# All score and maximum products as 64-row pairs, two steps in one burst

## The edit

Each score term becomes a pair of 64-row products, one in each half of the array and each for its own 128 keys; for that the low queries are loaded into `qb` as well, and the row maximum moves to a buffer of its own, `mb`, stored at rows 0 and 64 and multiplied by a tile of ones. `score_low` is gone. The loop takes two steps at a time: maximum and score products of two steps, then the value products of both. Scores run two steps ahead of the values (LEAD), DVE's splits one (VLEAD), the maxima ten products ahead (OFF). ACT's order follows.

```diff
-LEAD = 3
-VLEAD = 2
+LEAD = 2
+VLEAD = 1
...
-OFF = 8
+OFF = 10
...
-                sp.dma_start(kb[0:DK, a, QW:N], dk_lo[r, QW:N]).then_inc(set_in[a], 16)
+                sp.dma_start(kb[0:DK, a, :], dk_lo[r, :]).then_inc(set_in[a], 16)
+                sp.dma_start(qb[0:DK, a, :], q_lo[r, :]).then_inc(set_in[a], 16)
...
-                sp.dma_start(qb[0:1, a, :].rearrange("o (t p) -> o t p", t=T), mrow[:, a, :]
-                             ).then_inc(mrow_in[a], 16)
+                for row in (0, DK):
+                    sp.dma_start(mb[row:row + 1, a, :].rearrange("o (t p) -> o t p", t=T), mrow[:, a, :]
+                                 ).then_inc(mrow_in[a], 16)
...
+            nc.gpsimd.memset(mb[:, :, :], 0.0).then_inc(pads, 1)
+            nc.gpsimd.memset(one, 1.0).then_inc(pads, 1)
...
-                for j in range(PS):
+                for j in range(0, PS, 2):
                     g = 2 * MXH * p + AHEAD + j
+                    ahead = not (last and j + LEAD >= PS)
                     if j - 1 in TURN and g <= HEADS_MAX:
                         relu(g - 1)
-                    if j not in TURN and g < HEADS_MAX:
+                    if g < HEADS_MAX:
                         relu(g)
-                    if j % STEPS == STEPS - 1:
-                        copy_o(j // STEPS, p)
-                    if p < PAIRS - 1 or j + LEAD < PS:
+                    if ahead:
                         exp(j + LEAD, p)
+                    if j + 1 not in TURN and g + 1 < HEADS_MAX:
+                        relu(g + 1)
+                    if ahead:
+                        exp(j + LEAD + 1, p)
+                    if (j + 1) % STEPS == STEPS - 1:
+                        copy_o((j + 1) // STEPS, p)
...
-                for i in range(2):
-                    kt = slice((2 * k + i) * P, (2 * k + i + 1) * P)
-                    o = ps[:, 2 * (s % 2) + i, :]
-                    last = nc.tensor.matmul(o, ka[:, a, kt], qa[:, a, q], start=(k < 2), stop=False,
-                                            skip_group_check=True)
-                    if k < 2:
-                        last = nc.tensor.matmul(o, kb[:, a, kt], qb[:, a, q], start=False, stop=True,
-                                                skip_group_check=True)
+                terms = [(ka, (qa, qb)), (ka, (qb, qa)), (kb, (qa, qb))]
                 if k < 2:
-                    last.then_inc(scores, 1)
-
-            def score_low(s):
-
-                s_ = s % PS
-                a, b, k = s_ // HS, s_ % HS // STEPS, s_ % STEPS
-                if k < 2:
-                    return
-                q = slice(b * QW, (b + 1) * QW)
-                for i, (rows, moving) in enumerate(((slice(0, DK), qa), (slice(DK, P), qb))):
-                    last = nc.tensor.matmul(ps[:, 2 * (s % 2) + i, :], kb[rows, a, (2 * k + i) * P:(2 * k + i + 1) * P],
-                                            moving[rows, a, q], start=False, stop=True, skip_group_check=True)
+                    terms.append((None, (mb, mb)))
+                for n, (keys, moving) in enumerate(terms):
+                    for i, rows in enumerate((slice(0, DK), slice(DK, P))):
+                        kt = slice((2 * k + i) * P, (2 * k + i + 1) * P)
+                        last = nc.tensor.matmul(ps[:, 2 * (s % 2) + i, :],
+                                                keys[rows, a, kt] if keys is not None else one[rows, :],
+                                                moving[i][rows, a, q], start=(k < 2 and n == 0),
+                                                stop=(n == len(terms) - 1), skip_group_check=True)
                 last.then_inc(scores, 1)
...
-                for j in range(PS):
+                for j in range(0, PS, 2):
                     ahead = not (last and j + LEAD >= PS)
-                    turn = j in TURN and not (last and j == TURN[1])
+                    turn = j + 1 in TURN and not (last and j + 1 == TURN[1])
+                    late = j - 1 in TURN
                     g = 2 * MXH * p + AHEAD + j
 
                     def maxima(g):
@@ -1168,22 +1163,21 @@
                         if g <= HEADS_MAX:
                             base(g - 1)
 
-                    edge = j % STEPS == 0
-                    if not edge:
-                        weigh(j, 0, p)
-                    if j - 1 in TURN:
-                        maxima(g - 1)
+                    maxima(g - 1 if late else g)
                     if ahead:
                         score(j + LEAD, p)
-                    if j not in TURN:
+                    if late:
                         maxima(g)
                     if ahead:
-                        score_low(j + LEAD)
-                    if edge:
-                        weigh(j, 0, p)
+                        score(j + LEAD + 1, p)
+                    if j + 1 not in TURN:
+                        maxima(g + 1)
+                    weigh(j, 0, p)
                     weigh(j, 1, p)
                     if turn:
-                        turn_max(2 * p + TURN.index(j) + 1)
+                        turn_max(2 * p + TURN.index(j + 1) + 1)
+                    weigh(j + 1, 0, p)
+                    weigh(j + 1, 1, p)
 
             pe.wait_ge(wo_split, 3)
             for i in range(UNITS // 2):
```

More of the change, by code:

```diff
@@ L51 @@
 QK_STORES = (32, 48)
-M_LOADS, SET_LOADS = 80, 112
+M_LOADS, SET_LOADS = 80, 128
 def macaron_kernel(nc, y, wq_t, wk_t, wv_t, wo_t, bq, bk, bv, bo, w_gate, w_up, w_down, out):
@@ L142, in macaron_kernel @@
         mk = C(N, F16)
+        mb = C(2 * N, F16)
+        one = C(P, F16)
         vs_ = C(2 * T * VW, F16)
@@ L163, in macaron_kernel @@
         qa, ka = halves(qa), halves(ka)
-        qb, kb = halves(qb), halves(kb)
+        qb, kb, mb = halves(qb), halves(kb), halves(mb)
         mq, mk = halves(mq), halves(mk)
@@ L315, in _ @@
                 store_v(0, s)
-            sp.wait_ge(pads, 3)
+            sp.wait_ge(pads, 2)
             load_set(0, 0)
@@ L1096, in score @@
                     pe.wait_ge(set_in[a], SET_LOADS * n)
-                    pe.wait_ge(mrow_in[a], 16 * n)
+                    pe.wait_ge(mrow_in[a], 32 * n)
                 if s >= 2:
@@ L1153, in _ @@
                         score(s, 0)
-                        score_low(s)
                 diff(g)
```

## The program it belongs to

```python
att = einsum('bhqd,bhkd->bhqk', q, k) * scale      # 16 heads, 2048 x 2048
att = softmax(att, axis=-1)
out = einsum('bhqk,bhkd->bhqd', att, v)
x = x + 0.5 * ffn(layernorm(x))
x = x + attn(layernorm(x))
x = x + 0.5 * ffn(layernorm(x))
```

## The kernel as it stood

| what | value |
|---|---|
| median of 3 runs | 1333.49 us (1331.53 to 1336.57) |
| profiled execution, its own time | 1336.37 us |
| its span; mean granted TensorE clock | 1334.6 us; 0.957 |
| PE busy; weight loads (PEld) busy | 1192.7 us (89%); 648.7 us (49%) |
| DVE, ACT, POOL busy | 1133.6 (85%), 960.5 (72%), 664.0 us (50%) |
| PE's share of the chain that ended last | 77% |

### One profiled run, no edit

The page is one execution under the profiler, slowest core; times in us unless marked ns, Lnnn a source line. Parts: engine busy times, 40 slices in busy tenths (PEclk is TensorE's granted clock), DMA queues, the critical chain, the costliest instruction groups (busy, mean ns, idle before and its releaser), DMA issues.

```text
span 1334.6 us, 32634 instructions
## 1 busy us (share of the span) xinstructions
PE 1192.7 (89%) x12699; PEld 648.7 (49%) x12699; DVE 1133.6 (85%) x2110; ACT 960.5 (72%) x1264; POOL 664.0 (50%) x880
## 2 busy tenths in 40 slices
PE   3557677699999999999999999999999999998665
PEld 1345222255555555555555555555555555567544
DVE  7996897588888889898988989898988989874896
ACT  2223776588888888888888888888888888767431
POOL 1461004045556555555555555555555555793164
PEclk8796989799999999999999999999999999999887
DMA  3000866704040404304040412314040312000000
GB/s 113 0 1 5 314 264 228 185 6 94 2 94 3 94 12 84 81 15 94 2 95 2 94 48 49 67 29 95 2 95 16 80 31 42 2 1 2 1 13 20
DMA packets 63833, 82.62 MB, mean 62 GB/s; under 512 B 38272, under 2 KB 47424, under 8 KB 63680
## 3 DMA queue, kind: packets, MB, share of 16 engines
q1 hardware_dynamic: 63680, 80.53, 24.1%
HBM read 53.11 MB, written 27.33 MB: 60 GB/s over the span
## 4 chain that ended last, share of the span: by engine, by line
PE 77%; DVE 14%; issue 4%; ACT 2%; DMA 1%; POOL 1%; SPq 1%; POOLq 0%; DVEq 0%; ACTq 0%
PE ps L1139 22%; PE ps L1104 17%; PE ps L1052 12%; PE ps L1143 9%; PE ps L1120 7%; PE ps L1107 4%; DVE arena L690 2%; DVE arena L859 1%; DVE arena L695 1%; DVE arena L686 1%; PE ps L1080 1%; DVE arena L692 1%; DVE arena L685 1%; PE ps L1062 1%; DVE arena L825 1%
## 5 line engine op out<-in xcount | busy, mean ns | idle before, releaser
L441 POOL TENSOR_TENSOR arena<-arena 128x256 f16<-128x256 f32 (+1 forms) x512 | 405.4, 793 | 437.1 <-ACT arena L585 435.5
L844 DVE TENSOR_TENSOR arena<-arena 128x768 f16<-128x768 f32 (+1 forms) x512 | 537.4, 1050 | 19.2 <-ACT arena L585 17.6
L585 ACT ACTIVATE arena<-ps 128x1024 f32<-128x1024 f32 x512 | 522.8, 1023 | 16.2 <-PE ps L1120 10.6
L1139 PEld LDWEIGHTS ps<-arena 128*128 128x128 bf16 x4096 | 358.7, 97 | 187.4 <-issue 185.1
L825 DVE CUSTOM_DVE_ANT_0 arena<-ps,arena 128x512 f32<-128x512 f32 x512 | 352.6, 689 | 113.8 <-PE ps L1062 108.1
L1139 PE MATMUL ps<-arena 128*128 128x129 f16 x4096 | 435.6, 223 | 1.2 <-POOL arena L441 0.9
L568 ACT ACTIVATE arena<-ps 128x512 f32<-128x512 f32 x512 | 306.4, 599 | 161.5 <-PE ps L1052 157.9
L1143 PE MATMUL ps<-arena 128*128 128x65 f16 x4096 | 415.8, 193 | 0.0
L1143 PEld LDWEIGHTS ps<-arena 128*128 128x128 f16 x4096 | 365.9, 99 | 0.9
L1104 PE MATMUL ps<-arena 128*128 128x512 f16 x1024 | 327.8, 381 | 0.0
L1052 PE MATMUL ps<-arena 64*128 64x512 f16 x512 | 200.2, 391 | 4.5 <-ACT arena L568 4.4
(11 more groups left out here) (125 smaller groups left out, 1155.4 us busy)
## 6 DMA issues: line engine op xcount, KB each, us to landing
arena<-q_hi SPq DMA_DIRECT2D x64, 256.0 KB, 5.2
v_all<-arena SPq DMA_DIRECT2D x16, 516.0 KB, 2.6
arena<-v_all SPq DMA_DIRECT2D x16, 516.0 KB, 7.5
arena<-dk_hi SPq DMA_DIRECT2D x32, 256.0 KB, 4.2
q_hi<-arena SPq DMA_DIRECT2D x8, 512.0 KB, 2.6
q_lo<-arena SPq DMA_DIRECT2D x8, 512.0 KB, 2.6
dk_hi<-arena SPq DMA_DIRECT2D x8, 512.0 KB, 3.6
dk_lo<-arena SPq DMA_DIRECT2D x8, 512.0 KB, 3.2
```

Of the source, the lines that this page charges most:

```text
L441: nc.gpsimd.tensor_tensor(pl[:, r, 0:n], pf[:, r, 0:n], pf[:, r, 0:n].bitcast(BF16)[:, 1::2], ALU.subtract).then_inc(split_p, 1)
L585: nc.scalar.activation(pf[:, s % RING, :].rearrange("p (b c) -> p b c", b=2), ps[:, 2 * (s % 2):2 * (s % 2) + 2, :], ACT.Exp, scale=DK ** -0.5
L844: nc.vector.tensor_tensor(pl[:, r, n:2 * QW], pf[:, r, n:2 * QW], pf[:, r, n:2 * QW].bitcast(BF16)[:, 1::2], ALU.subtract).then_inc(split_ ...
L1139: nc.tensor.matmul(o, pf[:, r, cols].bitcast(BF16)[:, 1::2], vt, start=(k == 0 and i == 0 and q % 2 == 0), stop=False, skip_group_check=True)
```

## A guess before measuring

The prediction took the tensor engine as the limit: halving tiling changes saves 0.1 us a step, 51 us over 512 steps, cut by expected waits to 0.07 a step, 36 us, giving 1298 us, range 1276 to 1336.

## Measured

Faster: a run takes 3.3% less time than it did.

The changed kernel takes 1289.56 us (median of 4 runs, 1287.79 to 1291.51) against 1333.09 us for the kernel before (1331.53 to 1336.57): a ratio of 0.967, 95% interval 0.9647 to 0.9694, or 43.5 us less.

What follows compares the result with a forecast made beforehand.

Steps and rivals of the forecast that it cites:

- PE sets the pace, and the columns stay the same: In the attention loop the tensor engine is the limit, busy 100.00 of 100 us at 1.85 us a step, with columns unchanged.
- Each change of tiling costs 0.1 us, and halving them saves 51 us: In the step loop, two switches between 128-row and 64-row products per step become two per two steps: 0.1 us over 512 steps.
- Not all of it will be had: In the loop, near-level PE, DVE and ACT and splits one step ahead make some pairs wait: 0.07 us a step gained.
- the 1.78 forecast: Expected time of one attention-loop step in us after the change, 0.07 less than before.
- Nothing was counted for the work around the loop: Stages before and after attention are untouched and the extra loads small, so they were given no time.
- The total, 36 us forecast: Whole kernel: 36 us gained, giving 1298 us; chance 0.79 of being faster by over 0.5%.
- A slower time of about 1355 us: DVE and ACT stall the burst every pair of steps, 3.8 us rather than 3.7; slower by over 0.5% had chance 0.12.
- The danger of the shorter leads: In the loop, shorter leads and grouped demand could make DVE and ACT stall the burst: 1.90 us a step.

## Review

### Why the prediction was right

The main cause: PE spends 0.09 to 0.10 us at each change between 128-row and 64-row products, and the change does away with 520 of 1028 of them in the attention loop, since two steps share one burst of 64-row products. Putting one 128-row product of four columns back into each of the 256 bursts (two changes of tiling each) brought the kernel from 1289.6 to 1339.9 us, while a pair of 64-row products of four columns in the same place brought it only to 1295.2. The difference, 44.7 us, is 0.087 us for each of 512 changes; with nothing charged to the small product itself it is 50.4 us, 0.098 for each. The kernel before took 1333.1 us, 43.5 more than the changed one. The Trainium skill says in "TensorEngine Tiling (Array Packing)", Tiling Modes, Key Properties, that a change of the tiling mode, not merely of the tile, drains the engine. The traces agree: each such change delays the next product by 0.09 to 0.10 us.

Point by point:

- PE sets the pace, and the columns stay the same. Right: PE was busy for 99.69 of 100 us afterwards too, and a pair of 64-row products still follows the one before in 0.22 us. With the 64-row form alone, one step at a time with the old leads, nothing was gained: that kernel took 1343.1 us, against 1332.9 for the kernel before.
- Each change of tiling costs 0.1 us, and halving them saves 51 us. Right in mechanism, and in size to within a seventh: 0.087 to 0.098 us by the added products. The attention loop, from its first value product to its last, took 50.8 us less in the profiled executions.
- "Not all of it will be had": 15 us were taken off because DVE's and ACT's loads and the shorter leads would make PE wait. This was the mis-sized term. The loop took 1.763 us a step rather than the 1.78 forecast, and PE lost little to waits: its value products waited 3.8 us and its maximum products 5.5 in the whole loop. DVE was 96% busy and did not hold PE up: the maximum product stands at the head of the burst, DVE's maximum (0.69 us) and split (1.11) follow it, and the split is due 2.5 us after it.
- Nothing was counted for the work around the loop. Its first value product started 4.0 us later than before, a small loss that was not forecast.
- The total, 36 us forecast and 43.5 measured, is closer than its parts: what was deducted for waits hardly came, while the later start, and a price somewhat under 0.1 us if the lower of the two measured ones holds, took other microseconds. That these errors went opposite ways was luck.
- A slower time of about 1355 us was put down to 1.90 us a step. By its own numbers that sum gives about 1359 (0.05 us more in each of 512 steps); nothing hangs on it.
- The danger of the shorter leads was real, though, and the two-step order keeps it away. With the three leads changed and nothing else, each step became a ring of product, maximum and split, and the kernel took 1899.2 us.
- The 64-row form was taken for a mere means of having fewer changes of tiling. A burst of two steps with the old products, with as few changes, took 1438.3 us: the two `diff` products (of the two maximum products of a step the one that ACT reads) then had at most 0.65 us of work between their starts, and the second could start only 1.08 us after the first, when ACT had freed their one bank. This accounts for 125 of the 149 us that it took more than the changed kernel, where they are mostly 1.53 us apart or more.

With the changed form and leads but one step to a burst the kernel took 1373.6 us, 84 more than the changed one. The 519 added changes explain 45 to 51, value products that waited for the copy of the output block 14, and `base` products (the maximum products that DVE reads) that waited for DVE's previous maximum 22. What stays open: the 64-row form alone cost 10 us, and in its trace the `base` products, beside the changes of head, wait for DVE and start 10 us later in sum than in the kernel before; why DVE was later there was not isolated. Nor was it tested what within a change of tiling takes the 0.09 us.

### What to carry to other kernels

Where TensorE is the limit and a loop alternates between full-height and half-height products, count the changes and not only the columns: read the start of the first product after each change against the usual distance, and multiply. Grouping two iterations halves them. It paid here because the bank that is used twice within the group has its reader's time as work between its two uses, and because what the other engines need comes first in the group. Leads and order are one design; neither should be moved without the other. And a wait of one half of a pair does not show as idle time of PE while the other half runs: compare the starts of the two.

### What was not expected of the hardware

- A 128-row product of four columns between 64-row pairs costs 0.175 us more than a pair of 64-row products of four columns in the same place, which costs 0.022 us.
- The weight load of a product starts early within one tiling and late across a change. Weight loads in the kernel after, at the last 64-row pair of a burst and the first value product behind it:

```profile
606.02 0.09 PEld L1058 LDWEIGHTS ps<-arena 64*128 64x128 f16 x1
...
606.54 0.10 PEld L1134 LDWEIGHTS ps<-arena 128*128 128x128 bf16 x1 [0.42 <-issue]
```

The first belongs to the product that starts at 606.24, 0.22 us later; the second to the value product of 606.55, which follows it at once. A load takes 0.09 to 0.10 us, about the price of a change. That the load, no longer hidden, is the whole of the price is a guess that no run isolates.

- The same operations of POOL and DVE took other times after the change. POOL's four operations on an output block became about twice as long (446 to 734 ns before, 1056 to 1444 after), though their shapes stayed the same; the profile page's row for the first of them in the kernel after:

```profile
L456 POOL TENSOR_TENSOR arena<-arena 128x256 f32<-128x256 f32 x64 | 92.4, 1444 | 1.0 <-ACT arena L596 1.0
```

Before it was 46.9 us, 734 ns each. POOL's splits at the same time went from 793 to 674 ns, and DVE's from 1050 to 1116 ns. PE hardly waited for POOL (3.3 us in all), so this cost next to nothing here; why the four became longer was not tested.
